# Second mixture: sum and norm on the expert tile, normed rows scattered into the output

### What does this kernel compute?

```python
y = layernorm(x + cross_attention(x, ctx))        # eps 1e-5
probs = softmax(y @ Wg + bg)                      # 16 experts, the best one is taken
h = relu(y @ W1[e] + b1[e]) @ W2[e] + b2[e]       # e: the row's expert, F = 512
out = layernorm(y + gate * h)                     # gate * h is 0 for a row beyond its expert's 256
```

### What was edited?

In the last cross attention ACT norms each row a second time (`plain`), with the root of what a row's plain norm would have if nothing were added to it (the norm of the norm), into `xplain`, and SP stores four sequences at a time to the output. This covers every row. In the mixture the tile's rows are at hand in `xg`, so DVE adds them to the gated output at once (`z`), and takes statistics and aggregate for the tile; POOL takes the roots for a batch of one, two or four tiles, ACT norms into `yo`, and POOL scatters `yo` into the output over the plain rows. The part behind the last scatter is gone, and so are `results1` and its zero fill. Twelve buffers of slots are used instead of eight.

```diff
 cross attention, ACT:
+            def plain(row):
+                n, b = row // 4, row % 4
+                act.wait_ge(s_rstd, n + 1)
+                wait(act, s_out[n % 2], 16 * (n // 2))
+                nc.scalar.activation(xplain[n % 2][:, b, :], ysum[n % 2][:, b, :], ACT.Identity,
+                                     scale=rstd[n % 2][:, 1, b:b + 1], bias=nmr[n % 2][:, 1, b:b + 1]).then_inc(s_renorm, 1)
...
 cross attention, SP:
+                n = quad_at(t, 27)
+                if n is not None and not normed:
+                    sp.wait_ge(s_renorm, 4 * n + 4)
+                    sp.dma_start(dst[4 * n:4 * n + 4].rearrange("b t d -> t b d"), xplain[n % 2][:]).then_inc(s_out[n % 2], 16)
...
 expert_pass:
-    NX = 8
+    NX = 8 if normed else 12
...
+    BATCHES = ((0, 2), (2, 4), (4, 8), (8, 12), (12, 14), (14, 15), (15, 16))
+    NZ = 10
+    batch_of = lambda j: next(q for q, (a, b) in enumerate(BATCHES) if a <= j < b)
+    NORM_AT = []
+    for a, b in BATCHES:
+        for t in range(a, b):
+            NORM_AT.append(min(max(b + 1, NORM_AT[-1] + 1 if NORM_AT else 0), max(b + 1, NT - 1)))
+    normed_by = lambda j: [t for t in range(len(NORM_AT)) if NORM_AT[t] == j]
...
 ACT:
+            def norm(j):
+                act.wait_ge(s_r2, 4 * batch_of(j) + 4)
+                wait(act, s_o[j % NY], 16 * NW * (j // NY))
+                for a in range(NW):
+                    ins = nc.scalar.activation(yo[j % NY][:, a, :], z[j % NZ][:, a, :], ACT.Identity, scale=rstd[:, j, a:a + 1],
+                                               bias=nmr[:, j, a:a + 1])
+                ins.then_inc(s_ln, 1)
...
             for j in range(NT):
                 tile(j + 2), hidden(j + 1), high(...)
+                for t in ([] if normed else normed_by(j)):
+                    norm(t)
+            for j in range(NT, NT + 4):
+                for t in ([] if normed else normed_by(j)):
+                    norm(t)
...
 POOL:
+            def root(q):
+                a, b = BATCHES[q]
+                pool.wait_ge(s_mv2, b)
+                nc.gpsimd.tensor_scalar(veps[:, a:b, :], mv[:, a:b, :, 1], LN_EPS, None, ALU.add).then_inc(s_r2, 1)
+                nc.gpsimd.tensor_scalar(nmean[:, a:b, :], mv[:, a:b, :, 0], -1.0, None, ALU.mult).then_inc(s_r2, 1)
+                pool.wait_ge(s_r2, 4 * q + 2)
+                nc.gpsimd.tensor_tensor(rstd[:, a:b, :], veps[:, a:b, :],
+                                        expo8[:, 0:NW * (b - a)].rearrange("p (t a) -> p t a", a=NW), ALU.pow).then_inc(s_r2, 1)
+                pool.wait_ge(s_r2, 4 * q + 3)
+                nc.gpsimd.tensor_tensor(nmr[:, a:b, :], nmean[:, a:b, :], rstd[:, a:b, :], ALU.mult).then_inc(s_r2, 1)
...
+            for q, (a, b) in enumerate([] if normed else BATCHES):
+                root(q)
+                for j in range(a, b):
+                    scatter(j)
...
 DVE:
             def result(j):
                 dve.wait_ge(s_Y, j + 1)
+                if not normed:
+                    i, at = j % 2, j % NZ
+                    wait(dve, s_ln, j - NZ + 1)
+                    for a in range(NW):
+                        ins = nc.vector.scalar_tensor_tensor(out=z[at][:, a, :], in0=pY[i][:, a * D:(a + 1) * D],
+                                                             scalar=xg[j % NX][:, a, D + 1:D + 2], in1=xg[j % NX][:, a, 0:D],
+                                                             op0=ALU.mult, op1=ALU.add)
+                    ins.then_inc(s_y, 1)
+                    dve.wait_ge(s_y, j + 1)
+                    for a in range(NW):
+                        ins = nc.vector.bn_stats(stats[i][:, a, :], z[at][:, a, :])
+                    ins.then_inc(s_st, 1)
+                    dve.wait_ge(s_st, j + 1)
+                    for a in range(NW):
+                        ins = nc.vector.bn_aggr(mv[:, j, a, :], stats[i][:, a, :])
+                    ins.then_inc(s_mv2, 1)
+                    return
```

More of the change, by code:

```diff
@@ L161, in cross_attention_pass @@
         ysum, stats = many("ysum", 2, [P, QUAD, D]), many("stats", 2, [P, 6])
-        NR = 2 if normed else 1
+        NR = 2
         mv = many("mv", 2, [P, QUAD, 2])
@@ L195, in cross_attention_pass @@
             crow = b2r
+            xplain = many("xplain", 2, [P, QUAD, D])
         if planned:
@@ L397, in _ @@
                         store(4 * n + b)
-            if normed:
-                for i in range(NXO):
-                    sp.wait_ge(s_out[i], 16 * (B // NXO))
+                n = quad_at(t, 27)
+                if n is not None and not normed:
+                    sp.wait_ge(s_renorm, 4 * n + 4)
+                    sp.dma_start(dst[4 * n:4 * n + 4].rearrange("b t d -> t b d"), xplain[n % 2][:]).then_inc(s_out[n % 2], 16)
+            for i in range(NXO if normed else 2):
+                sp.wait_ge(s_out[i], 16 * (B // NXO if normed else NQUAD // 2))
             sp.wait_ge(s_c2l, 1)
@@ L714, in _ @@
                     n = quad_at(t, 23 + b)
-                    if n is not None and normed:
-                        norm(4 * n + b)
+                    if n is not None:
+                        (norm if normed else plain)(4 * n + b)
                 if masked and t in slot_items and slot_items[t][1] == "xT":
@@ L772, in roots @@
                 wait(pool, s_ln, 4 * (n - 1))
-                if normed:
-                    wait(pool, s_renorm, 4 * (n - 1))
+                wait(pool, s_renorm, 4 * (n - 1))
                 var, mean = mv[i][:, :, 1], mv[i][:, :, 0]
                 nc.gpsimd.tensor_scalar(veps[:, 0, :], var, LN_EPS, None, ALU.add)
-                if normed:
-                    nc.gpsimd.tensor_scalar(veps[:, 1, :], var, 1.0 + LN_EPS, LN_EPS * LN_EPS, ALU.mult, ALU.add)
+                nc.gpsimd.tensor_scalar(veps[:, 1, :], var, 1.0 + LN_EPS, LN_EPS * LN_EPS, ALU.mult, ALU.add)
                 nc.gpsimd.tensor_scalar(nmean[:, 0, :], mean, -1.0, None, ALU.mult).then_inc(s_half, 1)
@@ L891, in add @@
                 wait(dve, s_ln, 4 * (n - 1))
-                if normed:
-                    wait(dve, s_renorm, 4 * (n - 1))
+                wait(dve, s_renorm, 4 * (n - 1))
                 nc.vector.tensor_tensor(ysum[n % 2][:, b, :], msc[:, P:2 * P], xin[n % 3][:, b, :], ALU.add).then_inc(s_y, 1)
@@ L1098, in cross_attention_pass, with own_attention_pass @@
     release_semaphores(nc, sems)
-def own_attention_pass(nc, tag, src, dst, w, k, unused_slots, sums):
+def own_attention_pass(nc, tag, src, dst, w, k, unused_slots):
     HC = H // 2
@@ L1150, in own_attention_pass @@
         veps, rstd = many("veps", 2, [P, 1]), many("rstd", 2, [P, 1])
-        unused, zeros = sb("unused", [P, 4 * RW]), sb("zeros", [P, 4 * D])
+        unused = sb("unused", [P, 4 * RW])
         fills = [(t[r:r + 4 * P, :].rearrange("(p c) d -> p (c d)", c=4), unused) for t in unused_slots
                  for r in range(0, t.shape[0], 4 * P)]
-        fills += [(sums[r:r + 4 * P, :].rearrange("(p c) d -> p (c d)", c=4), zeros) for r in range(0, S * B, 4 * P)]
         def ps(name):
@@ L1249, in _ @@
                     if t == 0:
-                        sp.wait_ge(s_blank, 2)
+                        sp.wait_ge(s_blank, 1)
                     to, frm = fills[t]
@@ L1486, in _ @@
             nc.gpsimd.memset(unused[:], 1.0).then_inc(s_blank, 1)
-            nc.gpsimd.memset(zeros[:], 0.0).then_inc(s_blank, 1)
             pool.wait_ge(s_c[2], 16 * 4)
@@ L1586, in own_attention_pass, with expert_pass @@
     release_semaphores(nc, sems)
-def expert_pass(nc, mix, src, dst):
+def expert_pass(nc, mix, src):
     tag, w, k, slots, results = mix.tag, mix.w, mix.k, mix.slots, mix.results
@@ L1596, in expert_pass @@
     FIRST_LATE, NS = 2 * mix.early, 2 * E
-    NX = 8
+    NX = 8 if normed else 12
     NY = 4
     NST = 6
-    NGOT = 3
+    BATCHES = ((0, 2), (2, 4), (4, 8), (8, 12), (12, 14), (14, 15), (15, 16))
[6 more added lines that the diff above has]
+    normed_by = lambda j: [t for t in range(len(NORM_AT)) if NORM_AT[t] == j]
     sems = []
@@ L1619, in wait @@
                 eng.wait_ge(s, value)
-        ident, expo4 = sb("ident", [P, P]), sb("expo4", [P, QUAD])
+        ident, expo8 = sb("ident", [P, P]), sb("expo8", [P, 2 * QUAD])
         ones_w = sb("ones_w", [P, W], F16)
@@ L1632, in expert_pass @@
         if not normed:
-            got, out = many("got", NGOT, [P, top, QUAD, D]), many("out", 2, [P, QUAD, D])
-            stats, mv = many("stats", 2, [P, QUAD, 6]), many("mv", 2, [P, QUAD, 2])
-            veps, rstd, nmean, nmr = (many(a, 2, [P, QUAD]) for a in ("veps", "rstd", "nmean", "nmr"))
+            z, stats = many("z", NZ, [P, NW, D]), many("stats", 2, [P, NW, 6])
+            mv = sb("mv", [P, NT, NW, 2])
+            veps, rstd, nmean, nmr = (sb(a, [P, NT, NW]) for a in ("veps", "rstd", "nmean", "nmr"))
         NH = NF * W // 512
@@ L1648, in expert_pass @@
         s_pos = sem("by_position")
-        s_got = [sem(f"fetched{i}") for i in range(NGOT)]
```

(40 more changed lines are left out.)

### What does the profiler show before the change?

How to read it: one execution, slowest core, us unless ns; L and a number is a source line. 1 busy time by engine, 2 the same in 40 slices (tenths; PEclk the granted TensorE clock), 3 DMA queues, 4 the chain that set the end, 5 groups by cost and what they waited for, 6 DMA issues and landing times. The chain is left out here.

```text
span 1534.2 us, 38788 instructions
## 1 busy us (share of the span) xinstructions
PE 1242.6 (81%) x13015; PEld 877.2 (57%) x13083; DVE 1118.5 (73%) x2562; ACT 918.3 (60%) x2561; POOL 882.9 (58%) x996
## 2 busy tenths in 40 slices
PE   5899999999999689989887389992549989886590
PEld 2566666666666455555554279982525556554580
DVE  6998989989896377787876546653858787885474
ACT  3887878888788366666664234432536666664343
POOL 3867766767676545567778635553543334454264
PEclk9999999999999899999998689995979999998795
DMA  4444434343220232222210122245132222110434
GB/s 166 155 153 152 156 140 162 145 149 110 74 82 28 71 74 59 51 60 72 56 48 29 43 63 79 73 99 116 42 97 64 58 53 58 50 35 11 118 97 113
DMA packets 157476, 132.74 MB, mean 87 GB/s; under 512 B 61846, under 2 KB 115397, under 8 KB 157283
## 3 DMA queue, kind: packets, MB, share of 16 engines
q1 hardware_dynamic: 149284, 116.22, 25.0%
q0 software_dynamic: 6656, 11.94, 2.4%
q10 hardware_dynamic: 1344, 2.10, 0.6%
HBM read 45.54 MB, written 44.45 MB: 59 GB/s over the span
## 5 line engine op out<-in xcount | busy, mean ns | idle before, releaser
L870 DVE TENSOR_REDUCE cross_negmax<-cross_scores 128x4 f32<-128x512 f32 x256 | 174.8, 686 | 63.6 <-PE cross_scores L510 62.1
L1460 POOL TENSOR_TENSOR own_pn<-own_p,own_recip 128x512 f32<-128x512 f32 x128 | 133.4, 1042 | 122.5 <-DVE own_recip L1514 120.0
L1468 POOL TENSOR_TENSOR own_qk_sum<-own_straight,own_swapped 128x512 f32<-128x512 f32 x128 | 172.2, 1345 | 38.3 <-DMA own_swapped<-own_crossed 33.5
L636 ACT ACTIVATE cross_pt<-cross_scoresT 128x512 f32<-128x512 f32 x256 | 152.3, 596 | 58.1 <-PE cross_scoresT L523 57.6
L1408 ACT ACTIVATE own_p<-own_scores,own_negmax 128x128 f32<-128x128 f32 x512 | 182.4, 376 | 6.3 <-DVE own_negmax L1520 6.3
L762 POOL TENSOR_TENSOR cross_less<-cross_addmask,cross_negmax 128x512 bf16<-128x512 bf16 x128 | 134.7, 1066 | 73.8 <-DVE cross_negmax L870 51.2
L522 PE MATMUL cross_scoresT<-cross_identb,cross_less 128*128 128x128 bf16 x1024 | 144.1, 221 | 16.5 <-POOL cross_less L762 12.9
L765 POOL CAST cross_less<-cross_negmax 128x512 bf16<-128x512 f32 x128 | 77.9, 618 | 122.4 <-DVE cross_negmax L870 111.5
L523 PE MATMUL cross_scoresT<-cross_q,cross_kblock 128*128 128x128 f16 x1024 | 144.0, 221 | 0.0
L630 ACT ACTIVATE cross_high<-cross_proj,cross_low_bias,cross_low_rows 128x512 f16<-128x512 f32 x120 | 93.1, 776 | 81.6 <-PE cross_proj L415 81.0
L522 PEld LDWEIGHTS cross_scoresT<-cross_identb,cross_less 128*128 128x128 bf16 x1024 | 101.7, 100 | 42.0 <-POOL cross_less L762 19.5
(11 more groups left out here) (367 smaller groups left out, 4129.7 us busy)
## 6 DMA issues: line engine op xcount, KB each, us to landing
own_swapped<-own_crossed SPq DMA_DIRECT2D x256, 128.0 KB, 2.0
slots<-own_unused SPq DMA_DIRECT2D x76, 260.0 KB, 2.3
cross_kblock<-cross_krows SPq DMA_DIRECT2D x256, 32.0 KB, 1.9
cross_wstage<-in_mix_w SPq DMA_DIRECT2D x32, 256.0 KB, 3.1
mix0x_xg<-slots SPq DMA_DIRECT2D x40, 130.0 KB, 2.4
cross_cin<-in_ctx SPq DMA_DIRECT2D x16, 256.0 KB, 2.9
cross_xin<-after SPq DMA_DIRECT2D x16, 256.0 KB
mix1x_stage<-in_mix_w SPq DMA_DIRECT2D x16, 256.0 KB, 3.5
```

Source lines behind the costliest of these rows:

```text
L636: nc.scalar.activation(pt[u % 3][:], stp[u % 2][:], ACT.Exp, scale=scale).then_inc(s_exp, 1)
L870: nc.vector.tensor_reduce(negmax[u % NB][:], scp[u % 2][:].rearrange("p (h t) -> p h t", h=HU), AX.X, ALU.max, negate=True).then_inc(s_max, 1)
L1460: nc.gpsimd.tensor_tensor(pn[i][:], p[i][:], recip[i][:].unsqueeze(2).to_broadcast([P, HU, P]), ALU.mult)\
L1468: nc.gpsimd.tensor_tensor(qk_sum[f % NQS][:], straight[i][:], swapped[i][:], ALU.add).then_inc(s_qk, 1)
```

### How fast was the old version?

| what | value |
|---|---|
| time, median of 3 runs | 1533.35 us (1533.05 to 1537.95) |
| profiled execution: its own time, its span | 1536.03 us, 1534.2 us |
| PE, DVE, ACT, POOL busy, whole span | 81%, 73%, 60%, 58% |
| mixture of layer 1, first transpose to end | 1434.02 to 1534.2 us |
| its part after the last `down` product | about 40 us |
| 1434 to 1448 us: PE, DVE, ACT busy | 12.97, 6.77, 6.56 of 14 us |
| 1448 to 1464 us: PE, DVE, ACT, POOL busy | 16.00, 15.66, 10.81, 9.76 of 16 us |
| 1464 to 1480 us: PE, DVE, ACT, POOL busy | 16.00, 13.15, 8.18, 9.97 of 16 us |
| 1494 to 1534 us: PE, DVE, ACT, POOL busy | 0.29, 15.96, 13.17, 18.94 of 40 us |
| 1160 to 1210 us (last cross attention): PE, DVE, ACT, POOL busy | 46.29, 38.61, 33.97, 17.35 of 50 us |
| gate product 128x128 (L1887), norm by ACT 128x128 (L1829) | 342 ns, 481 ns each |
| statistics 128x128 (L1917), aggregate (L1922) | 281 ns, 157 ns each |

### What happened to the run time?

Change in run time: +2.6%.

The changed kernel takes 1575.31 us (median of 4 runs, 1573.01 to 1576.1) against 1534.84 us before (median of 4): 1.0256 times the time before, 95% interval 1.0239 to 1.0273. (The ratios in this document are taken over all runs of a kernel and differ a little from the quotient of two medians.) The change costs 40 us.

The account below looks back on a forecast made before the run. It took the mixture's tiles at 3.42 us each, with DVE full in the first eight, and POOL's chain at the end as the bound; -11.9 + 6 + 1 = -4.9 us gave 1528.5 us, range 1523 to 1535.

Parts of the forecast that it names:

- 11.9 us less behind the last product: Mixture's end: POOL's scatters, roots and norms replace the removed serial part and end at 1522.3 us, 11.9 us less than before.
- 6 us more for DVE in the first eight tiles: Mixture: DVE has no idle time there; some 0.8 us more per result step stretches eight tiles by about 6 us.
- 1 us more in the cross attention: Last cross attention: the double norm adds 32 x 0.48 us to ACT, busy 34 of 50 us; counted as 1 us.
- The root of tiles 8 to 11 comes late on GpSimd: Mixture: tile 7's scatter and this root precede the norm of 8, delaying the last hidden layer by 1 us.
- an exposed norm: Mixture's end: a norm in POOL's chain, priced at 1.0 us, three of them 3.0 us.
- The way it named for a slower result: Half of 15 us of added norms shows in cross attention, DVE's steps cost 1.2 us a tile: 1538.8 us.

### Why was the prediction wrong?

It forecast 1528.5 us, a gain of 5, as the sum of three terms: 11.9 us less behind the last product, 6 us more for DVE in the first eight tiles, 1 us more in the cross attention. The kernel takes 1575.3 us, 2.56% longer than before. Two steps failed: the sum has no term for SyncE's order of loads, which cost 23 to 24 us, and its 1 us for the cross attention looks at ACT alone and leaves out GpSimd's roots, which cost 13 to 18 us.

**The main cause, which it missed: a closed ring of waits through SyncE's order, 23 to 24 us.** The prediction added up what each engine has to do in a tile and looked at the order of work on DVE, ACT and POOL, but not at SyncE's. There, weight loads stand behind slot loads that wait for a scatter. The change put ACT's norm ahead of the scatter, and on ACT the norm stands behind the split of the weights: weights, split, norm, scatter, slot load, weights. Four gaps of 5.05 to 6.69 us on DVE, each ahead of its split of a tile's weights, show it, and with the weight loads issued first, and nothing else altered, all four vanished, the mixture fell from 125.3 to 101.3 us and the kernel to 1546.2 us. The Trainium skill ("DMA: Bandwidth & Descriptors", section "Anatomy of one DMA — SWDGE (gpsimd) path") says that the DMA engines do not wait on semaphores and that the issuing sequencer does it before dispatch. By that rule a wait of one load holds every load that stands behind it in SyncE's program, and the trace agrees: the slot load went out at 1478.20 us, 0.01 us after the scatter had landed, and the weights, whose staging buffers DVE had freed by 1466.6 us, only at 1478.62.

**The second cause, a step it priced at 1 us: the cross attention, 13 to 18 us.** The prediction looked at ACT, which now norms each row twice, and gave it 1 us. For ACT that was near: with ACT's norms and the stores alone in the kernel before, the cross attention took 309.8 us against 309.4 in the one trace, and the kernel 3.0 us longer by the medians. The cost came with the roots on GpSimd, which the sum left out: each of eight root steps is 0.89 us longer, in front of a mask that TensorE needs. With that longer step alone in the kernel before, the cross attention took 324.3 us, 14.9 more, and the kernel 1548.5 us, 12.7 more. The trace splits the 14.9 us: with the same 2926 matmuls TensorE is idle 6.0 us longer, which is what its waits for masks grew by (3.6 to 9.6 us), and busy 8.9 us longer. The busy part goes with the clock: between 1200 and 1400 us the granted clock averages 0.97, 1.00, 0.93 and 0.97 of full speed in four windows of 50 us, where it was 1.00 before. In the changed kernel it is 5.1 us of idle and 12.5 us of busy time, together the 17.6 measured; the trace of the changed kernel with the weight loads issued first, which has the same cross attention, shows 13.4. No run holds the clock fixed, so that the falls come from these pauses is read from the rows and not tested by itself. The Trainium skill ("TensorE: Matmul & The Clock Gate", section "What's actually happening") says that the clock has two levels, 1.2 and 2.4 GHz, and is set by how busy the array has been recently. The trace agrees: 0.50 or 1.00 where a short window holds no change, and each fall between 1150 and 1400 us comes behind a pause of PE. In the changed kernel four of five such pauses were at a mask held up by the root step; the fifth, a wait of 2.00 us for DVE, stands in the kernel before too and was not followed by a fall there.

**DVE has no time free in the first eight tiles, +6 us.** Right as a mechanism, and near in size. The sum, the statistics and the aggregates cost 0.61 us a tile more than the gate product alone, not 0.8, so 8 x 0.61 = 4.9 us. With the weight loads issued first another 1.2 us comes in these tiles from a wait the prediction did not have: ACT's norm of tile 2 stood 2.59 us for GpSimd's root of tiles 2 and 3, behind the scatters of tiles 0 and 1, and one tile took 5.25 us instead of 4.03.

**The root of tiles 8 to 11 comes late on GpSimd and delays the last hidden layer by 1 us.** Right as a mechanism; the last tile took 4.92 us where it had taken 3.20 before, so 1.7 us. The sum priced every root step at 1.95 us, as for four columns; that of four tiles has eight columns and took 2.61 us.

**The part behind the last product becomes 11.9 us shorter, with that delay taken off.** Right in kind and too large. From the last result step on, the end comes 9.3 us sooner, so 7.6 net of the 1.7. From the end of a root to the next scatter it is 1.72 us, not the 1.0 of an exposed norm, and it comes three times at the end. From the start of the last scatter to the end of the kernel it is 4.5 us, not the 3.0 that the sum has. With the ring broken, loop and tail nearly cancel: 70.7 instead of 62.8 us in the loop, 30.5 instead of 39.9 behind it, 1.4 us of gain where the prediction had 5.9 for the mixture.

**The way it named for a slower result** was ACT's norms in the cross attention and DVE's waits between its three steps, 1538.8 us. Neither is what happened: the norms cost 3.0 us by the medians and not 7.5, and DVE's steps cost 0.61 us a tile and not 1.2.

### What carries over to other kernels?

Here a new step between a result and the release of its buffer cost more than all other parts of the change: 24 of 40 us. Where a change does that, write down who waits for that buffer, on every queue, and what stands behind that wait in the issuing engine's order; if the list comes back to the new step, the loop can run at the ring's latency, about 10 us a tile here, and not at the busiest engine's pace of 4.03. Loads that wait for nothing late belong ahead of those that do. And price added work by what is queued behind it on its engine: 32 norms of 0.48 us on an ACT with time free cost 3.0 us by the medians, while eight times 0.89 us on an engine that is mostly idle, but stands ahead of TensorE's next operand, cost 13 to 15 us, about two times its length.

### What did the runs show of the hardware?

The power on GpSimd took 0.72 us for 128x2, 1.04 for 128x4 and 1.67 for 128x8: about 0.4 us and 0.16 for each column, so taking roots for several tiles in one instruction saves only the first part. And TensorE's clock fell to its lower level behind short pauses: in the kernel with the longer roots alone PE was busy 0.90 and 1.32 of 2 us in two windows, was at half clock in the window from 1334 to 1336 us, and at full clock again from 1338 us on. In the kernel before, with root steps 0.9 us shorter, it never fell between 1150 and 1400 us, although PE stood still for 2.00 us in one piece ahead of 1308.42 us; in three traces with the longer roots it was at the lower level for about 14, 16 and 20 us of these 250 (estimates from the granted clock in windows of 2 us). A scatter of 128 rows by GpSimd started 1.27 us after the one before it and, in the chains of waits, landed 2.1 to 2.3 us after its start, once 3.5 us.
